# ScalarE instead of VectorE writes the normalized tile of 18 of the 21 layer norms, as x*r + (-m r)

## The chip, the cores and the metric

The kernel runs on the eight cores of one Trainium2 chip. Each core computes one quarter of the output rows of one of the two batches, and no core waits for another. The metric is the device time of the slowest core in microseconds. Each core has five engines that run their own instruction streams and meet only through semaphores: TensorE (PE, matmuls; PEld is its weight load), VectorE (DVE), ScalarE (ACT), GpSimd (POOL), and SyncE (SP), which starts the DMAs.

## The reference

Six layers act one after the other on a stream x of shape 2 x 2048 x 128, each on a normalized copy of x:

```python
def _layernorm(x, axis=-1, eps=1e-05):
    m = jnp.mean(x, axis=axis, keepdims=True)
    v = jnp.var(x, axis=axis, keepdims=True)
    return (x - m) / jnp.sqrt(v + eps)

x = x + 0.5 * _L0_ffn_ref(_layernorm(x), Wg, Wu, Wd)      # 8 experts, silu(x@wg)*(x@wu)@wd, 128 -> 512 -> 128
x = x + _L0_attn_ref(_layernorm(x), ...)                   # 16 heads of 8, rows in 4 interleaved groups
x = x + 0.5 * _L0_ffn_ref(_layernorm(x), Wg, Wu, Wd)
x = x + 0.5 * _L1_ffn_ref(_layernorm(x), ...)              # router, top 2 of 16 experts, 128 -> 64 -> 128
x = x + _L1_attn_ref(_layernorm(x), ...)                   # 8 heads of 64, one key/value head
x = x + 0.5 * _L1_ffn_ref(_layernorm(x), ...)
```

The normalization (m, v, and the normalized rows) is what the change touches. Everything else stays.

## The kernel before

A core holds its 2048 rows of x in the tile X as four groups of 512 rows; a group is four tiles of 128 rows (the partitions) by 128 channels. All layers work on the transposed group, 128 channels by 512 rows, as a pair of 16-bit tiles: XTH (the rounded value) and XTL (the rest). A product of two such pairs is three matmuls (split3, lines 315 to 317).

A layer norm of one group is a chain over four engines. VectorE takes the statistics of its four tiles (norm_stats: bn_stats L251, bn_aggr L255 into MV, with the mean in column 0). GpSimd makes r = (v + eps)^-0.5 (norm_rstd: L264 into VE, L267 into RS, both 128x4). VectorE then writes the normalized tile XN, four instructions of 128x128, each (x - m) * r (norm_apply, L278). TensorE transposes XN into bank 7 of PSUM (norm_transpose, L290). ScalarE copies that to XTH (norm_hi, L303; for layer 4 by way of XA, L298 and L301), and VectorE takes the rest into XTL (norm_lo, L309). With the six layers counted from 0, there are three sets of these tiles, or chains: f for layers 0, 1 and 3, a for layer 2, m for layers 4 and 5. In the trace the normalized tiles are XNf, XNa, XNm.

The order of every engine's instructions is written out by hand. layer0_pe, layer0_act, layer0_pool and layer0_dve loop over the same steps n = 0, 1, 2, ...; step n of the first 256 is one expert chunk of 128 hidden columns: gate matmuls (WG) and up matmuls (WU), ScalarE's silu or tanh (SG, L637 or L640), VectorE's product H (L721 or L725), ScalarE's 16-bit copy HH (L649), GpSimd's rest HL (L677), and four steps later the down matmuls (WD, which read HH and HL). Around steps 55 to 195 the attention of layer 1 is interleaved into the same loop, and from step 207 on the first mixture layer (tiles MG, MU, MD, MH, MHH, MHL, UC, GB, SGM), which runs alone from about step 256. Tables such as CF, C0 and CM say at which step of a group each piece of its norm comes: in CF statistics at 7, the normalized tile at 9, the transpose at 15 or 11; in CM at 6, 7 and 8. During the first 72 us VectorE and GpSimd also split the FFN weights (L533), and later the other weights (L398, L437).

Of the kernel before, what the change touches and what calls it, by code (L numbers as in the profile page):

```python
# [59 lines left out]
def program(nc, d):  # L60
    ctx = ExitStack()
    with ctx:  # L62
        def sb(name, shape, dt=F32, at=None):
            return (at or ctx).enter_context(nc.sbuf_tensor(name, shape, dt))
# [56 lines left out]
        class Chain:  # L121
            def __init__(self, tag):
                self.bst = sb(f"BST{tag}", [P, TG, 6])
                self.mv = sb(f"MV{tag}", [P, TG, 2])
                self.ve = sb(f"VE{tag}", [P, TG])
                self.rs = sb(f"RS{tag}", [P, TG])
                self.xn = sb(f"XN{tag}", [P, TG, C])
                self.sem = sems(f"norm_{tag}", "stats agg var rstd xn xp xthi xt" + " aff" * (tag == "m"))

# [97 lines left out]
        def chain(p):  # L227
            return chains[chain_of[p]]

        def nf(p, g):  # L230

            return {0: 0, 1: NG, 2: 0, 3: 2 * NG, 4: 0, 5: NG}[p] + g
# [13 lines left out]
        def norm_stats(v, p, g):  # L246

            r = nf(p, g)
            for i in range(TG):
                src = X[:, ds(g * TG + i, 1), :]  # L250
                nc.vector.bn_stats(chain(p).bst[:, i, :], src).then_inc(chain(p).sem["stats"], 1)  # L251
            v.wait_ge(chain(p).sem["stats"], (r + 1) * TG)
            carry_v()
            for i in range(TG):
                nc.vector.bn_aggr(chain(p).mv[:, i, :], chain(p).bst[:, i, :]).then_inc(chain(p).sem["agg"], 1)  # L255

        def norm_rstd(pool, p, g):

            r = nf(p, g)
            pool.wait_ge(chain(p).sem["agg"], (r + 1) * TG)  # L260
            carry_pool()

            once = (1.0, EPS) if p != 4 else (1.0 + EPS, EPS * EPS)
            nc.gpsimd.tensor_scalar(chain(p).ve[:, :], chain(p).mv[:, :, 1], *once, ALU.mult, ALU.add)\  # L264
                .then_inc(chain(p).sem["var"], 1)
            pool.wait_ge(chain(p).sem["var"], r + 1)
            nc.gpsimd.tensor_tensor(chain(p).rs[:, :], chain(p).ve[:, :], NHALF[:, :], ALU.pow)\  # L267
                .then_inc(chain(p).sem["rstd"], 1)

        def norm_apply(v, p, g):  # L270

            r = nf(p, g)
            v.wait_ge(chain(p).sem["rstd"], r + 1)
            if nf(p, g):
                v.wait_ge(chain(p).sem["xp"], nf(p, g))
            for i in range(TG):
                src = X[:, ds(g * TG + i, 1), :]
                nc.vector.tensor_scalar(chain(p).xn[:, i:i + 1, :], src, chain(p).mv[:, i, 0:1], chain(p).rs[:, i:i + 1],  # L278
                                        ALU.subtract, ALU.mult).then_inc(chain(p).sem["xn"], 1)
# [13 lines left out]
        def norm_hi(a, p, g, bank):  # L293

            a.wait_ge(chain(p).sem["xp"], nf(p, g) + 1)
            dst = XTH[p % 2][:, ds(g * GT, GT)]
            if p == 4:
                nc.scalar.activation(XA[:, :], PS[:, bank, :], ACT.Identity, bias=NB[:, 0:1],  # L298
                                     scale=NW[:, 0:1]).then_inc(chain(p).sem["aff"], 1)
                a.wait_ge(chain(p).sem["aff"], g + 1)  # L300
                nc.scalar.copy(dst, XA[:, :]).then_inc(chain(p).sem["xthi"], 1)  # L301
            else:
                nc.scalar.copy(dst, PS[:, bank, :]).then_inc(chain(p).sem["xthi"], 1)  # L303
# [312 lines left out]
        def layer0_act(a, s, sa):  # L616
# [7 lines left out]
            for n in range(N_STEPS):  # L624
# [4 lines left out]
                g = early_norm(n, "hi")  # L629
                if g is not None:  # L630
                    norm_hi(a, 0, g, C_BANK)
                if n < FFN_N:
                    a.wait_ge(s["gate"], n + 1)
                    if n >= 2:
                        a.wait_ge(s["prod"], n - 1)
                    if by_silu(n):
                        nc.scalar.activation(SG[:, n % 2, :], PS[:, ffn_bank(n, 0), :], ACT.Silu)\  # L637
                            .then_inc(s["silu"], 1)
                    else:
                        nc.scalar.activation(SG[:, n % 2, :], PS[:, ffn_bank(n, 0), :], ACT.Tanh, scale=0.5)\  # L640
                            .then_inc(s["tanh"], 1)
# [239 lines left out]
        def route_keep(a, s, g, off):  # L881

            a.wait_ge(s["st"], g + off + 1)
            nc.scalar.copy(S2[:, ds(g % NG * GT, GT)], PS[0:80, C_BANK, :].bitcast(F16)[:, 0:GT]).then_inc(s["s2"], 1)
# [137 lines left out]
        def moe_act(a, s, r, half, span, kv):  # L1022
# [34 lines left out]
            gi = moe_routed(r, span, KEEP[late_span(span)])  # L1057
            if gi is not None:
                route_keep(a, s, gi, 0)
            gi = moe_closing(r, span, "hi")  # L1060
            if gi is not None:
                norm_hi(a, 4, gi, C_BANK)
# [244 lines left out]
        def att1_pe(pe, s):  # L1307
# [94 lines left out]
            keep_warm(14)  # L1402
            pe.wait_ge(chain(5).sem["agg"], (nf(5, 0) + 1) * TG)
            keep_warm(22)
            pe.wait_ge(chain(5).sem["rstd"], nf(5, 0) + 1)
            keep_warm(16)
            norm_transpose(pe, 5, 0, W_BANK)
            keep_warm(18)
# [69 lines left out]
        def att1_dve(v, s):  # L1478
# [47 lines left out]
                    nc.vector.tensor_tensor(AOL[:, :], PS[:, A_BANK, :], AOH[:, :], ALU.subtract).then_inc(s["aolo"], 1)  # L1526

            v.wait_ge(s["wo"], ROUNDS)
            carry_v()
            y = PS[:, W_BANK, :].rearrange("p (t c) -> p t c", c=C)  # L1530
            for i in range(TG):
# [444 lines left out]
```

## Time and profile before

| | |
|---|---|
| time, median of 3 runs | 1084.87 us (1083.92 to 1084.96) |
| the profiled execution's own time | 1083.33 us |
| its span on the slowest core | 1081.3 us (cores 1077.4 to 1081.3) |
| PE busy | 972.1 us, 90% |
| VectorE busy | 803.6 us, 74% |
| ScalarE busy | 680.9 us, 63% |
| GpSimd busy | 638.5 us, 59% |
| mean granted TensorE clock | 0.987 (0.987 to 0.992 on the eight cores) |

The profile is of one execution on core 0. The span runs from the first to the last instruction; the device time is 2.0 us longer. Busy time counts instructions at work, with overlapping ones merged. A number in square brackets behind a row of the timeline is how long the engine had sat idle before that instruction, and behind the arrow stands what ended the idle time. The granted clock is a share of 2.4 GHz.

### The profile page before, as it was taken

The numbers are of one execution on the slowest core, as the hardware profiler recorded it, in microseconds if no ns is written. First come the engines' busy times: TensorE is split into PE (matmuls) and PEld (weight loads), VectorE is DVE, ScalarE is ACT, GpSimd is POOL, SyncE is SP. The second block draws the span as 40 slices with busy tenths as digits, with TensorE's granted clock in tenths as the row PEclk, the third lists the DMA queues.
The fourth block names the chain that finished last, engine by engine and source line by source line (L and its number), as shares of the span: only waits on it lengthen the run. The fifth ranks groups of instructions, "written<-read, shape, count | busy, mean of one in ns | idle before, by whom it ended". The sixth has DMA issues, their size and how long they took to land. (4 is left out here: it accounts for less than half of the span.)

```text
span 1081.3 us, 18033 instructions; the slowest of 8 cores (1077.4 to 1081.3 us)
## 1 busy us (share of the span) xinstructions
PE 972.1 (90%) x6266; PEld 436.4 (40%) x6266; DVE 803.6 (74%) x1427; ACT 680.9 (63%) x1154; POOL 638.5 (59%) x655
## 2 busy tenths in 40 slices
PE   5899898999998998899889999999978779999986
PEld 2344333333333333333333344444434336656672
DVE  5888767877787789788887474665558888888666
ACT  5565446666656675666566755665656448787935
POOL 3887876545544555455643356664745338787833
PEclk9999999999999999999999999999999899999999
DMA  8410000000000000000000000000000000000000
GB/s 229 135 11 1 1 1 1 1 1 2 1 1 2 1 1 2 1 1 2 1 1 1 1 2 1 1 2 1 1 0 1 6 4 4 4 6 4 2 1 11
DMA packets 16714, 12.00 MB, mean 11 GB/s; under 512 B 4304, under 2 KB 13936, under 8 KB 16624
## 3 DMA queue, kind: packets, MB, share of 16 engines
q1 hardware_dynamic: 16624, 10.85, 3.9%
q8 instruction: 50, 0.82, 0.3%
q14 instruction: 40, 0.33, 0.1%
HBM read 10.06 MB, written 0.26 MB: 10 GB/s over the span
## 5 line engine op out<-in xcount | busy, mean ns | idle before, releaser
L677 POOL TENSOR_TENSOR HL<-H,HH 128x512 f16<-128x512 f32 x256 | 296.5, 1165 | 264.5 <-ACT HH L649 262.0
L649 ACT CAST HH<-H 128x512 f16<-128x512 f32 x256 | 158.0, 617 | 19.4 <-DVE H L721 19.2
L640 ACT ACTIVATE SG<-PS 128x512 f32<-128x512 f32 x127 | 75.9, 597 | 139.6 <-PE PS L317 139.2
L1754 DVE TENSOR_REDUCE MX<-PS 128x2 f32<-128x1024 f32 x128 | 156.2, 1220 | 9.8 <-PE PS L1593 9.8
L721 DVE SCALAR_TENSOR_TENSOR H<-SG,PS 128x512 f32<-128x512 f32 x129 | 87.8, 682 | 87.2 <-PE PS L317 45.0
L709 DVE SCALAR_TENSOR_TENSOR SG<-SG,PS 128x512 f32<-128x512 f32 x127 | 87.0, 685 | 79.9 <-ACT SG L640 79.0
L637 ACT ACTIVATE SG<-PS 128x512 f32<-128x512 f32 x129 | 76.8, 595 | 104.1 <-PE PS L317 103.8
L1469 POOL TENSOR_TENSOR PL<-P,PH 128x512 f16<-128x512 f32 x100 | 118.0, 1198 | 33.2 <-ACT PH L1440 30.1
L1681 ACT ACTIVATE P<-PS 128x1024 f32<-128x1024 f32 x128 | 130.5, 1020 | 0.5
L315 PE MATMUL PS<-XTH,WU 128*128 128x512 f16 x256 | 99.1, 387 | 8.3 <-DVE H L721 4.5
L315 PE MATMUL PS<-XTH,WG 128*128 128x512 f16 x256 | 98.3, 384 | 4.2 <-DVE SG L709 2.1
L315 PE MATMUL PS<-HH,WD 128*128 128x512 f16 x256 | 97.6, 381 | 3.0 <-POOL HL L677 2.4
L316 PE MATMUL PS<-XTL,WG 128*128 128x512 f16 x256 | 98.2, 384 | 0.0
L317 PE MATMUL PS<-XTH,WG 128*128 128x512 f16 x256 | 98.2, 383 | 0.0
L317 PE MATMUL PS<-XTH,WU 128*128 128x512 f16 x256 | 97.8, 382 | 0.0
L316 PE MATMUL PS<-XTL,WU 128*128 128x512 f16 x256 | 97.7, 382 | 0.0
L316 PE MATMUL PS<-HL,WD 128*128 128x512 f16 x256 | 97.5, 381 | 0.0
L317 PE MATMUL PS<-HH,WD 128*128 128x512 f16 x256 | 97.5, 381 | 0.0
L1271 DVE TENSOR_REDUCE MX<-PS 128x1 f32<-128x512 f32 x128 | 83.7, 684 | 16.8 <-PE PS L1263 16.3
L725 DVE TENSOR_TENSOR H<-SG,PS 128x512 f32<-128x512 f32 x127 | 86.2, 679 | 6.7 <-PE PS L317 5.7
L1436 ACT ACTIVATE P<-PS 128x512 f32<-128x512 f32 x119 | 72.0, 609 | 29.6 <-PE PS L1348 29.6
L1080 POOL TENSOR_TENSOR MHL<-MH,MHH 128x512 f16<-128x512 f32 x39 | 48.9, 1257 | 43.0 <-ACT MHH L1030 29.0
(276 smaller groups left out, 2071.7 us busy)
## 6 DMA issues: line engine op xcount, KB each, us to landing
WST<-in_L_ffn_Wg SPq DMA_DIRECT2D x8, 256.0 KB, 5.5
WST<-in_L_ffn_Wu SPq DMA_DIRECT2D x8, 256.0 KB, 5.4
WST<-in_L_ffn_Wd SPq DMA_DIRECT2D x8, 256.0 KB, 7.1
X<-in_L_attn_x SPq DMA_DIRECT2D x4, 256.0 KB, 7.9
RMD<-in_L_ffn_down_proj SPq DMA_DIRECT2D x1, 512.0 KB, 9.5
QB<-Q SPq DMA_DIRECT2D x8, 64.0 KB, 1.9
RWQ<-in_L_attn_Wq SPq DMA_DIRECT2D x1, 256.0 KB, 4.5
RWO<-in_L_attn_Wo SPq DMA_DIRECT2D x1, 256.0 KB, 6.9
```

Of the source, the lines that this page charges most:

```text
L315: nc.tensor.matmul(out, w[0], x[0], start=start, stop=False, **kw)
L316: nc.tensor.matmul(out, w[0], x[1], start=False, stop=False, **kw)
L317: return nc.tensor.matmul(out, w[1], x[0], start=False, stop=stop, **kw)
L649: nc.scalar.copy(HH[:, m % 4, :], H32[:, m % 4, :]).then_inc(s["hi"], 1)
L677: nc.gpsimd.tensor_tensor(HL[:, m % 4, :], H32[:, m % 4, :], HH[:, m % 4, :], ALU.subtract).then_inc(s["h"], 1)
L709: nc.vector.scalar_tensor_tensor(out=SG[:, n % 2, :], in0=SG[:, n % 2, :], scalar=1.0, in1=PS[:, ffn_bank(n, 0), :], op0=ALU.add, op1=ALU. ...
L721: nc.vector.scalar_tensor_tensor(out=H32[:, n % 4, :], in0=SG[:, n % 2, :], scalar=2.0, in1=PS[:, ffn_bank(n, 1), :], op0=ALU.mult, op1=AL ...
L725: nc.vector.tensor_tensor(H32[:, n % 4, :], SG[:, n % 2, :], PS[:, ffn_bank(n, 1), :], ALU.mult).then_inc(s["prod"], 1)
L1271: nc.vector.reduce_max(MX1[:, u % 4, i * NG + kc:i * NG + kc + 1], PS[:, M_BANK + t % 2, :], AX.X)\
L1469: nc.gpsimd.tensor_tensor(PL[:, st % RP, :], P1[:, st % 4, :], PH[:, st % RP, :], ALU.subtract).then_inc(s["plp"], 1)
L1681: nc.scalar.activation(P32[:, slot:slot + 2, :], PS[:, S0_BANK:S0_BANK + 2, :], ACT.Exp, scale=float(D0) ** -0.5).then_inc(s["p32"], 1)
L1754: nc.vector.reduce_max(MX[:, mu % 2, first:first + TG + 1:TG], PS[:, M0_BANK:M0_BANK + 2, :], AX.X)\
```

## The change

In norm_stats VectorE now also waits, before it overwrites the statistics, until the normalized tile of the norm before on the same chain is written and GpSimd has read its means. In norm_rstd GpSimd makes two more tiles of 128x4 behind RS: NM = -m and MRS = NM * RS, so that a norm now counts its semaphore rstd by three. A new function norm_apply_act lets ScalarE write XN as Identity(RS * x + MRS), four instructions of 128x128 with a scale and a bias per partition. norm_apply on VectorE stays for the first norm of all, for the last group of layer 4, and for the one norm of layer 5. The code thus moves 18 of the 21 norms (the trace has 84 instructions of L278: 48 on XNf, 16 on XNa, 20 on XNm, four to a norm).

```diff
@@ class Chain
+                self.nm = sb(f"NM{tag}", [P, TG])
+                self.mr = sb(f"MRS{tag}", [P, TG])
@@ norm_stats
             r = nf(p, g)
+            if r:
+                v.wait_ge(chain(p).sem["xn"], r * TG)
+                v.wait_ge(chain(p).sem["rstd"], 3 * r)
@@ norm_rstd
             nc.gpsimd.tensor_tensor(chain(p).rs[:, :], chain(p).ve[:, :], NHALF[:, :], ALU.pow)\
                 .then_inc(chain(p).sem["rstd"], 1)
+            nc.gpsimd.tensor_scalar(chain(p).nm[:, :], chain(p).mv[:, :, 0], -1.0, None, ALU.mult)\
+                .then_inc(chain(p).sem["rstd"], 1)
+            pool.wait_ge(chain(p).sem["rstd"], 3 * r + 2)
+            nc.gpsimd.tensor_tensor(chain(p).mr[:, :], chain(p).nm[:, :], chain(p).rs[:, :], ALU.mult)\
+                .then_inc(chain(p).sem["rstd"], 1)
+
+        def by_act(p, g):
+            return p < 5 and (p, g) not in ((0, 0), (4, NG - 1))
+
+        def norm_apply_act(a, p, g):
+            if not by_act(p, g):
+                return
+            r = nf(p, g)
+            a.wait_ge(chain(p).sem["rstd"], 3 * r + 3)
+            if r:
+                a.wait_ge(chain(p).sem["xp"], r)
+            for i in range(TG):
+                nc.scalar.activation(chain(p).xn[:, i, :], X[:, g * TG + i, :], ACT.Identity,
+                                     bias=chain(p).mr[:, i:i + 1], scale=chain(p).rs[:, i:i + 1])\
+                    .then_inc(chain(p).sem["xn"], 1)
 
         def norm_apply(v, p, g):
+            if by_act(p, g):
+                return
             r = nf(p, g)
-            v.wait_ge(chain(p).sem["rstd"], r + 1)
+            v.wait_ge(chain(p).sem["rstd"], 3 * r + 1)
@@ layer0_act, in step n, ahead of the silu of step n
+                g = early_norm(n - 1, "apply")
+                if g is not None:
+                    norm_apply_act(a, 0, g)
+                b = ffn_closing(n - 1, "apply")
+                if b is not None:
+                    norm_apply_act(a, *ffn_next(b))
+                g = att0_closing(n - 1 - ATT_AT, "apply")
+                if g is not None:
+                    norm_apply_act(a, 2, g)
@@ moe_act, second half of step r
+            gi = moe_closing(r, span, "apply")
+            if gi is not None:
+                norm_apply_act(a, 4, gi)
...
```

The two waits that the program has on rstd elsewhere are adapted to the count by three. TensorE's order and SyncE's stay as they were.

ScalarE's order around the second norm of the kernel (layer 0, group 1; WU, WD, WG are weight copies, SG the silu, HH the 16-bit copy of H), before:

```order
L649 CAST HH<-H 128x512
L528 CAST WU<-WST 128x512
L637 ACTIVATE SG<-PS 128x512
L649 CAST HH<-H 128x512
L528 CAST WD<-WST 128x512
L637 ACTIVATE SG<-PS 128x512
L649 CAST HH<-H 128x512
```

and now:

```order
L687 CAST HH<-H 128x512
L557 CAST WU<-WST 128x512
L675 ACTIVATE SG<-PS 128x512
L687 CAST HH<-H 128x512
L557 CAST WD<-WST 128x512
L293 ACTIVATE XNf<-X,MRSf,RSf 128x128 x4
L675 ACTIVATE SG<-PS 128x512
L687 CAST HH<-H 128x512
```

The four new instructions stand ahead of the silu of step 5, so that silu and everything behind it wait for them, and they for GpSimd's MRS.

ScalarE's order around group 1 of layer 4, where the mixture layer runs alone (MHH is the 16-bit copy of its product MH, UC and SGM its two activations, XA and XTH the transposed norm), before:

```order
L1052 ACTIVATE SGM<-PS,BGA 128x512
L1030 CAST MHH<-MH 128x512
L1036 ACTIVATE UC<-PS,BU 128x512
L1041 ACTIVATE UC<-UC,MOST 128x512
L1052 ACTIVATE SGM<-PS,BGA 128x512
L298 ACTIVATE XA<-PS,NB,NW 128x512
L301 CAST XTH<-XA 128x512
```

and now:

```order
L1090 ACTIVATE SGM<-PS,BGA 128x512
L293 ACTIVATE XNm<-X,MRSm,RSm 128x128 x4
L1068 CAST MHH<-MH 128x512
L1074 ACTIVATE UC<-PS,BU 128x512
L1079 ACTIVATE UC<-UC,MOST 128x512
L1090 ACTIVATE SGM<-PS,BGA 128x512
L327 ACTIVATE XA<-PS,NB,NW 128x512
L330 CAST XTH<-XA 128x512
```

Here the new instructions stand ahead of the copy MHH and of four more instructions that came before the norm's own XA.

VectorE's order around group 2 of layer 3 (step 233), before:

```order
L1124 SCALAR_TENSOR_TENSOR MH<-UC,GB 128x512
L721 SCALAR_TENSOR_TENSOR H<-SG,PS 128x512
L278 TENSOR_SCALAR XNf<-X,MVf,RSf 128x128 x4
L1106 TENSOR_SCALAR UC<-PS,BU 128x512
L721 SCALAR_TENSOR_TENSOR H<-SG,PS 128x512
```

The third row of it is gone, and the others close up.

## Rows read from the trace of the kernel before

**Rows 1.** The page: busy time, share of the span, instructions of each engine.

```profile
PE 972.1 (90%) x6266; PEld 436.4 (40%) x6266; DVE 803.6 (74%) x1427; ACT 680.9 (63%) x1154; POOL 638.5 (59%) x655
```

**Rows 2.** VectorE's writes of XNf: the tile's view (ns min/median/max).

```profile
L278 DVE TENSOR_SCALAR XNf<-X,MVf,RSf x48: 332/562/2161, 6.7 to 807.8; 128x128 f32<-128x128 f32 x48
```

**Rows 3.** Timeline, 23 to 31 us: start, duration, instruction [idle before].

```profile
23.16 1.43 POOL L267 TENSOR_TENSOR RSf<-VEf,NHALF 128x4 f32<-128x4 f32 x1
...
23.67 0.61 ACT L528 CAST WD<-WST 128x512 f16<-128x512 f32 x1
...
24.56 4.94 POOL L677 TENSOR_TENSOR HL<-H,HH 128x512 f16<-128x512 f32 x4
...
25.11 0.60 ACT L637 ACTIVATE SG<-PS 128x512 f32<-128x512 f32 x1 [0.83 <-PE PS L317]
...
25.77 0.39 PE L315 MATMUL PS<-HH,WD 128*128 128x512 f16 x1
...
26.18 4.50 DVE L278 TENSOR_SCALAR XNf<-X,MVf,RSf 128x128 f32<-128x128 f32 x4
...
30.79 0.63 PE L290 MATMUL PS<-ID,XNf 128*128 128x128 f32 x4 [2.26 <-issue]
```

**Rows 4.** Windows, 32 to 35.5 us: busy time by engine, then the granted clock.

```profile
32.00:35.50 3.50, 3.50 (x10) 1.18 (x9) 1.93 (x2) 2.46 (x5) 2.31 (x2) 0.51 1.08 345
```

**Rows 5.** Timeline of PE: the transposes of groups 2 and 3 of layer 0.

```profile
50.65 0.63 PE L290 MATMUL PS<-ID,XNf 128*128 128x128 f32 x4 [2.01 <-issue]
...
68.10 0.63 PE L290 MATMUL PS<-ID,XNf 128*128 128x128 f32 x4 [1.28 <-issue]
```

**Rows 6.** Timeline, 726 to 732 us: step 233.

```profile
726.22 4.24 DVE L278 TENSOR_SCALAR XNf<-X,MVf,RSf 128x128 f32<-128x128 f32 x4
...
731.17 0.39 PE L315 MATMUL PS<-XTH,MU 128*128 128x512 f16 x1 [2.41 <-DVE UC L1106]
```

**Rows 7.** Windows, 731 to 735.6 us, the same columns.

```profile
731.00:735.60 4.60, 4.43 (x13) 1.68 (x14) 2.00 (x4) 0.52 (x2) 0.00 (x0) 0.63 0.00 0
```

**Rows 8.** Groups by line: ScalarE's nearest kinds, and GpSimd's smallest.

```profile
L637 ACT ACTIVATE SG<-PS 128x512 f32<-128x512 f32 x129 | 76.8, 595 | 104.1 <-PE PS L317 103.8
...
L298 ACT ACTIVATE XA<-PS,NB,NW 128x512 f32<-128x512 f32 x4 | 3.1, 777 | 10.4 <-PE PS L290 10.4
...
L1071 ACT CAST V<-PS 128x256 f16<-128x256 f32 x4 | 1.5, 374 | 5.4 <-PE PS L317 5.4
...
L264 POOL TENSOR_SCALAR VEf<-MVf 128x4 f32<-128x4 f32 x12 | 2.3, 193 | 0.8
```

**Rows 9.** Timeline, 821 to 826 us: group 1 of layer 4.

```profile
821.65 1.04 POOL L267 TENSOR_TENSOR RSm<-VEm,NHALF 128x4 f32<-128x4 f32 x1
...
822.56 0.62 ACT L1030 CAST MHH<-MH 128x512 f16<-128x512 f32 x1 [2.78 <-DVE MH L1124]
...
823.87 0.39 PE L315 MATMUL PS<-MHH,MD 128*128 128x512 f16 x1 [1.78 <-POOL MHL L1080]
...
825.46 0.78 ACT L298 ACTIVATE XA<-PS,NB,NW 128x512 f32<-128x512 f32 x1 [0.37 <-PE PS L290]
```

**Rows 10.** Timeline, 806 to 809 us: group 3 of layer 3.

```profile
806.14 1.94 DVE L278 TENSOR_SCALAR XNf<-X,MVf,RSf 128x128 f32<-128x128 f32 x4 [0.91 <-POOL RSf L267]
...
806.50 0.72 ACT L1041 ACTIVATE UC<-UC,MOST 128x512 f32<-128x512 f32 x1
...
808.19 1.09 PE L290 MATMUL PS<-ID,XNf 128*128 128x128 f32 x4 [2.59 <-issue]
```

**Rows 11.** Timeline of PE: the first norm of layer 1.

```profile
108.74 0.39 PE L315 MATMUL PS<-HH,WD 128*128 128x512 f16 x1 [1.38 <-POOL HL L677]
```

**Rows 12.** Timeline, 314 us: ACT and PE beside the first norm of layer 2.

```profile
314.35 0.60 ACT L640 ACTIVATE SG<-PS 128x512 f32<-128x512 f32 x1 [1.51 <-PE PS L317]
...
314.51 0.39 PE L1587 MATMUL PS<-QA,KA 32*128 32x512 f16 x2 [0.20 <-DVE MX L1754]
```

**Rows 13.** Timeline of PE: behind group 3 of layer 2, group 1 of 3.

```profile
645.61 0.39 PE L315 MATMUL PS<-XTH,WU 128*128 128x512 f16 x1 [1.12 <-DVE H L721]
```

More of the change, by code:

```diff
@@ L1404, in att1_pe @@
             keep_warm(22)
-            pe.wait_ge(chain(5).sem["rstd"], nf(5, 0) + 1)
+            pe.wait_ge(chain(5).sem["rstd"], 3 * nf(5, 0) + 1)
             keep_warm(16)
@@ L1528, in att1_dve @@
             v.wait_ge(s["wo"], ROUNDS)
+            v.wait_ge(chain(4).sem["rstd"], 3 * NG)
             carry_v()
```

## The prediction

> **What bounds the kernel now.** I read the page's busy times first. PE is at work for 90% of the span, and no other engine for more than 74% [rows 1]. So the end is set by TensorE, and a change that leaves its matmuls alone can only win or lose time where TensorE stands still or runs at half clock. The second view is the table of windows, which shows where that is: the first 50 us, the hand-overs between groups, and the last mixture steps. The third is PE's timeline, read for numbers in square brackets; the fourth is what VectorE did in those gaps.
>
> VectorE's four writes of a normalized tile turn out to be far from equal. Of the 48 on XNf the quickest takes 332 ns, the middle one 562, the slowest 2161 [rows 2]. In the timeline four of them last 4.50 us while GpSimd works through four HL back to back in 4.94 us [rows 3]: one write for each GpSimd instruction, as if each had to let one pass. At the quickest rate four would be done in 1.33 us. TensorE's transposes wait for the fourth write, and the idle time in front of them ends with it: 26.18 + 4.50 = 30.68, and PE goes on at 30.79 after 2.26 us of idleness. (The label "issue" hides this; the times show it.)
>
> The Trainium skill has the mechanism, in "SBUF — State Buffer", section "Who interferes with whom": VectorE in a two-port mode and GpSimd take one shared pair of ports under an exclusive lock, the loser is blocked for a whole instruction, and ScalarE has ports of its own. The trace agrees on the first half (332 against 2161 ns); that ScalarE is exempt no row here shows for this form, and by the opposite the time would be that of the third rival.
>
> **What is removed.** Five places where PE waits, at once or by one step, for VectorE's writes.
> - Group 1 of layer 0: 2.26 us [rows 3]. The gap is followed by 3.5 us at a granted clock of 0.51 in which PE is busy throughout [rows 4], the lower level (1.2 GHz) instead of 2.4; the work in it would take about half as long, so 3.5 x 0.49 = 1.7 us more.
> - Groups 2 and 3: 2.01 and 1.28 us [rows 5]. The clock held behind these.
> - Group 2 of layer 3: four writes last 4.24 us, VectorE's next instruction UC starts only then, and PE stands 2.41 us for it [rows 6]. Then come 4.6 us at 0.63 [rows 7], so 4.6 x 0.37 = 1.7 us more.
>
> Sum: 2.26 + 1.7 + 2.01 + 1.28 + 2.41 + 1.7 = 11.4 us. It needs PE to find nothing else late. The next inputs behind the first gap are the silu and HH, treated below, and the weights, which are on chip steps before their use.
>
> **What is added on ScalarE.** No row shows a 128x128 activation with two operands per partition. From [rows 8]: 595 ns for 512 columns and 374 for 256, so 0.86 ns a column, and 264 ns for 128; XA, with both operands, costs 182 ns more than the plain form, which makes 446. UC from SBUF with one operand lasts 720 [rows 10], 34 more than 595 + 91, so I add 30 for the source. Neighbours overlap by 0.1 us (SG at 25.11 for 0.60, the next at 25.61). Four take 4 x 0.48 - 0.3 = 1.6 us; as the overlap may be larger for short ones I use 1.5. Bounds: 0.76 us (four plain ones) and 2.8 us (four of XA's 777 less the overlap). 18 norms make 27 us on an engine that is busy for 63%. A rule of the skill speaks against the move: "ScalarE: Activation LUTs", section "Rules for kernel authors", wants adds and multiplies on VectorE. By that page's prices (186 ns, 93 for each pointer operand, 0.833 a column, 93 of overlap) four cost an estimated 1.58 us against VectorE's 1.33; the sum would hardly change, since what counts here is VectorE's 4.5.
>
> **What is added on GpSimd.** Two instructions of 128x4, by the smallest kind 193 ns each, with a hand-over between them: 0.45 us a norm (0.39 at least, 0.7 at most). ScalarE's tile waits for the second, and the HL behind them too. At 25.77 PE's down matmul starts as the first HL of the four ends (24.56 + 1.2), so this is paid in full; the same at 108.74, where PE waits for HL [rows 11] in a stretch in which GpSimd has no pause. At groups 2 and 3 of layer 0 I count 0.2 each. Together 1.3 us lost.
>
> **What ScalarE's queue does.** In order, the four writes now hold the silu behind them.
> - Group 1 of layer 0: ScalarE is free at 24.28, MRS is there at 23.16 + 1.43 + 0.45 = 25.04, the tile at 26.5. SG moves from 25.11 to 26.5. The gate matmuls two steps on need it (two banks alternate here), at 28.6 at the earliest. The transposes come at 28.5. Hidden, as at groups 2 and 3.
> - In the attention stretch there are four hand-overs with eight norms. There ScalarE idles 1.51 us before SG at 314.35 [rows 12] and more elsewhere; the tile fits. In three of them PE waits 0.20 us for VectorE's maximum behind the first of the two tiles [rows 12]: 0.6 us won.
> - Near 640 us two norms follow each other. The second tile waits for an MRS that comes late on GpSimd, and SG behind it, but VectorE no longer holds H behind its writes. Of the 1.12 us that the up matmul waited for H [rows 13] I give back half: 0.6 us won (bounds 1.1 won, 1 lost).
> - Group 3 of layer 3: the tile stands behind UC, which ends at 806.50 + 0.72 = 807.2; so it is done at 808.7, where VectorE had it at 808.08 [rows 10]. 0.6 us lost. Bounds: 0 and 1.9.
> - Group 1 of layer 4, the worst: RS is ready at 822.69 and MRS at 823.14; the tile ends at 824.6. But MHH began at 822.56, after 2.78 us in which ScalarE had nothing to do, and four more instructions stood behind it and ahead of XA [rows 9]. They move by 2.05 us, of which 0.37 was idle: 1.7 us lost, where MHL is already waited for. Bounds: 0.5 and 3.
> - Group 2 of layer 4: the tile comes 1 us earlier than from VectorE, MHH 1.5 us later; 0.1 won. Group 0 is hidden by PE's work.
>
> **Sum.** -11.4 + 1.3 - 0.6 - 0.6 + 0.6 + 1.7 - 0.1 = -9.1 us. The profiled execution took 1083.33 us, which gives 1074.2. The median of the runs lies 1.54 us above it, so I predict 1075.8 us, 0.8% faster. What VectorE saves in busy time (72 writes, at the middle duration 40 us) is for the most part no gain.
>
> **Rivals.**
> 1. The stalls move. ScalarE's wait for MRS and its 1.5 us make silu or HH late in the same places, and the clock sinks once more behind a shorter gap. For it: ScalarE now takes part in every step, and both clock losses hang on single gaps. Against: ScalarE idles 0.83 us before SG in a step [rows 3], so lateness is worked off. Without the two clock terms (3.4 us), and 1 us lost near 640 us instead of 0.6 won: 1075.8 + 3.4 + 1.6 = 1080.8.
> 2. Slower: the place in ScalarE's queue is the price. Each of 18 norms holds silu, Exp and HH by 1.5 us and by the wait for GpSimd; where PE has no slack it loses the excess. With 1 us at each of 18: 1084.87 + 18 + 1.3 - 11.4 = 1092.8. It decides from 0.56 us a norm, (11.4 - 1.3) / 18. For it: group 1 of layer 4. Against: rows 12.
> 3. The change doesn't do what it says: ScalarE's writes too are held by GpSimd, 4.5 us at the same places. Then PE's transposes wait as before, and only the costs stay: 1084.87 + 1.3 + 0.6 + 1.7 = 1088.5. Against: ScalarE's UC at 806.50, from SBUF to SBUF, kept its 720 ns beside VectorE and GpSimd [rows 10].
> 4. No change: SG or HL stands just behind VectorE in each gap, so that only the 3.6 us of costs are won back: 1084.9.
>
> **Numbers.** The forecast holds at 0.61, the first rival at 0.22, the second at 0.07, the third at 0.03, the fourth at 0.07. The forecast's own range: with 0.76 us for a tile, and nothing lost in the mixture layer, 1072; with the upper bounds of both costs in ScalarE's queue (1.3 us more each) and 0.7 us for GpSimd's pair (0.7 more in all), 1079. For 8 in 10 I reach to 1071.5 below and past the first rival to 1083. Differences under 0.2% (2.2 us) can't be told from none. Faster: 0.61 + 0.22 = 0.83, same: 0.07, slower: 0.10.
>
> **What would show it.** XN on ScalarE at 0.4 to 0.5 us each, whatever GpSimd does. PE's bracketed idle before the transposes near 30, 50 and 67 us gone, and a clock of 1.0 from 26 us on; no gap and a full clock at what was 731. A later MHH and XA at group 1 of layer 4. Wrong it would be if SG's new lateness ends PE's waits in the first 70 us, if the clock is low there all the same, or if the attention stretch (200 to 600 us) grows longer.

## The result and the profile after

The changed kernel takes 1081.5 us (median of seven runs; 1080.23 us the fastest). Three of the seven ran at a lower clock on one die (1176 to 1198 us), and all ratios in this document leave such runs of either kernel out. Against the kernel before on the same chip the ratio is 0.9957, 95% interval 0.9945 to 0.9969, so the change won 4.7 us (3.4 to 6.0), about half of the 9.1 us that the forecast counted. The profiled execution took 1081.5 us.

The page of the changed kernel, which answers to [rows 1]:

```profile
span 1079.8 us, 18094 instructions; the slowest of 8 cores (1073.4 to 1079.8 us)
PE 974.9 (90%) x6266; PEld 438.3 (41%) x6266; DVE 757.7 (70%) x1355; ACT 707.3 (66%) x1226; POOL 649.3 (60%) x697
```

VectorE lost 46 us of busy time and ScalarE gained 26, and that says nothing about the time, since PE bounds the kernel in both. PE's line hardly moved. What did move is its idle time and its clock, place by place.

ScalarE's writes in the tile's view (ns min/median/max), on the slowest core, 3, against [rows 2]:

```profile
L293 ACT ACTIVATE XNf<-X,MRSf,RSf x44: 479/485/508, 24.2 to 801.3; 128x128 f32<-128x128 f32 x44
```

From 332 to 2161 ns the spread has shrunk to 479 to 508, whatever GpSimd does beside it. The third rival is out. Four writes take 1.65 us (forecast 1.5).

The timeline of the slowest core around group 1 of layer 0, which answers to [rows 3]:

```profile
22.23 1.46 POOL L272 TENSOR_TENSOR RSf<-VEf,NHALF 128x4 f32<-128x4 f32 x1
23.68 0.22 POOL L274 TENSOR_SCALAR NMf<-MVf 128x4 f32<-128x4 f32 x1
23.99 0.20 POOL L277 TENSOR_TENSOR MRSf<-NMf,RSf 128x4 f32<-128x4 f32 x1
24.14 4.96 POOL L715 TENSOR_TENSOR HL<-H,HH 128x512 f16<-128x512 f32 x4
24.22 1.66 ACT L293 ACTIVATE XNf<-X,MRSf,RSf 128x128 f32<-128x128 f32 x4 [0.86 <-POOL MRSf L277]
25.78 0.57 ACT L675 ACTIVATE SG<-PS 128x512 f32<-128x512 f32 x1
25.81 0.39 PE L344 MATMUL PS<-HH,WD 128*128 128x512 f16 x1 [2.55 <-POOL HL L715]
...
30.10 0.60 PE L319 MATMUL PS<-ID,XNf 128*128 128x128 f32 x4
```

The transposes of L319 have no bracket: PE no longer waits for the tile, as forecast. But the down matmul at 25.81 waits 2.55 us for the first HL. The same core in the kernel before, PE alone:

```profile
24.91 0.39 PE L315 MATMUL PS<-HH,WD 128*128 128x512 f16 x1 [1.58 <-POOL HL L677]
29.94 0.63 PE L290 MATMUL PS<-ID,XNf 128*128 128x128 f32 x4 [2.27 <-issue]
```

One gap of 2.27 us went, another grew from 1.58 to 2.55, and behind it the clock fell. At groups 2 and 3 there was no such wait before; now there is one in each, in the changed kernel:

```profile
44.16 0.39 PE L344 MATMUL PS<-HH,WD 128*128 128x512 f16 x1 [0.51 <-POOL HL L715]
60.82 0.39 PE L344 MATMUL PS<-HH,WD 128*128 128x512 f16 x1 [0.51 <-POOL HL L715]
```

From the start of one matmul to the start of the next this is 0.67 us more than where nothing waits.

In the window behind the first of these waits PE was busy throughout (busy time by engine, then the granted clock):

```profile
26.50:29.90 3.40, 3.40 (x10) 1.20 (x9) 0.75 (x2) 1.99 (x4) 3.40 (x4) 0.50 0.95 310
```

A granted clock of 0.50 is the lower level, 1.2 GHz; such a stretch is called a low stretch below. The forecast had expected a full clock here.

Which core one reads matters for that. The kernel before, in the windows 20 to 31 and 31 to 53 us on core 0 (the core of [rows 4]), and then in the second of them on core 3; behind the busy times the clock:

```profile
20.00:31.00 11.00, 7.31 (x26) 2.88 (x27) 10.91 (x32) 4.47 (x8) 7.83 (x8) 0.84 0.90 244
31.00:53.00 22.00, 19.99 (x89) 8.96 (x88) 17.07 (x29) 14.25 (x27) 17.48 (x16) 0.92 0.41 126
...
31.00:53.00 22.00, 20.00 (x96) 9.21 (x94) 18.92 (x30) 16.24 (x32) 18.80 (x18) 1.00 0.37 105
```

Core 0 had one low stretch near 22 us and one near 32; six cores had theirs near 48, behind the gap of group 2; core 3 had none. In the changed kernel six of the eight cores have one between 20 and 30 us (the clock of that window is 0.84 on five of them and 0.69 on core 7) and none has one from there to 90 us. On three of the six, cores 2 to 4, it begins at 26.3 to 26.5 us, behind the wait for HL; on the other three at 20.5 to 22.0 us, ahead of that wait. The early kind stands in the kernel before too (core 0) and in nearly every run below. The other kind goes with the pair: low stretches that begin between 25.6 and 27.6 us stand on two to five cores in each of the six kernels in which GpSimd's pair is ahead of HL in layer 0 (the changed one, e2, e3, e4, e6, e7), and on no core in the seven others.

At group 2 of layer 3 everything went as forecast. PE is busy without a pause up to 726 us, and its clock holds there and behind (the up matmul of the mixture, which waited 2.41 us in [rows 6], stands at 725.79 here):

```profile
721.00:726.00 5.00, 5.00 (x24) 2.29 (x24) 2.11 (x4) 3.90 (x9) 5.00 (x5) 1.00 0.01 3
726.00:731.00 5.00, 4.55 (x23) 2.04 (x21) 3.79 (x5) 3.02 (x7) 3.30 (x3) 1.00 0.00 0
```

In the mixture steps, PE and ScalarE of core 0 (the core of [rows 9, 10]), PE's waits first:

```profile
798.88 0.85 PE L319 MATMUL PS<-ID,XNf 128*128 128x128 f32 x4 [3.26 <-issue]
810.08 0.39 PE L344 MATMUL PS<-MHH,MD 128*128 128x512 f16 x1 [0.58 <-POOL MHL L1121]
815.21 0.39 PE L344 MATMUL PS<-MHH,MD 128*128 128x512 f16 x1 [2.79 <-POOL MHL L1121]
```

```profile
814.09 1.65 ACT L293 ACTIVATE XNm<-X,MRSm,RSm 128x128 f32<-128x128 f32 x4 [4.50 <-POOL MRSm L277]
815.64 0.60 ACT L1068 CAST MHH<-MH 128x512 f16<-128x512 f32 x1
```

The wait before the transposes of group 3 of layer 3 grew from 2.59 to 3.26 us, as forecast (0.6). At group 1 of layer 4 the wait for MHL (the rest of MH, made by GpSimd) grew from 1.78 to 2.79 us.

**The account by stretches.** TensorE issues the same 6266 matmuls in the same order in both kernels, so the time between the same two matmuls can be compared. The table gives the mean over the eight cores of the change against the kernel before, in us, one profiled execution each; stretches by the times of the kernel before, the last one up to the last matmul. The last column is the timed result, (ratio - 1) x 1084.9. The runs e1 to e11 are those of the next section.

| kernel | to 90 us | 90-130 | 130-580 | 580-720 | 720-745 | 745-905 | rest | sum | timed |
|---|---|---|---|---|---|---|---|---|---|
| changed | -4.4 | +0.6 | +0.5 | -0.4 | -4.0 | +3.9 | 0.0 | -3.8 | -4.7 |
| e1 one norm | +0.2 | 0.0 | 0.0 | 0.0 | -4.0 | +1.9 | 0.0 | -1.9 | -3.8 |
| e2 no mixture | -4.2 | +0.6 | +0.5 | -0.4 | -4.0 | +1.6 | 0.0 | -5.9 | -7.9 |
| e3 GpSimd only | -3.2 | +0.6 | +5.8 | -0.4 | -2.0 | +3.3 | +1.9 | +6.1 | +4.2 |
| e4 early norms | -3.8 | 0.0 | +0.7 | 0.0 | -0.8 | +0.6 | 0.0 | -3.3 | -4.7 |
| e5 pair behind HL | -6.3 | +0.6 | +2.6 | -0.4 | -4.0 | +5.1 | 0.0 | -2.4 | -3.8 |
| e6 selected | -3.9 | 0.0 | +0.6 | -0.4 | -4.0 | -0.7 | 0.0 | -8.3 | -11.3 |
| e7 warm gap | -3.5 | +0.6 | +0.3 | -0.4 | -4.0 | +0.3 | 0.0 | -6.6 | -8.8 |
| e8 mixture only | +0.2 | 0.0 | +0.2 | 0.0 | -0.2 | +4.0 | 0.0 | +4.2 | +3.0 |
| e9 selected, behind | -6.4 | 0.0 | +0.2 | -0.4 | -4.0 | +0.7 | 0.0 | -9.9 | -13.0 |
| e10 the same, warm | -6.6 | 0.0 | 0.0 | -0.4 | -4.0 | +0.7 | 0.0 | -10.3 | -12.9 |
| e11 short HL | -7.4 | 0.0 | +0.5 | 0.0 | -0.8 | +0.6 | 0.0 | -7.1 | -8.5 |

A sum and a timed result differ by some 1 to 3 us, because the one is a mean over cores in one execution and the other the slowest core over several. The stretches are for finding places; the verdicts rest on the ratios.

### The profile page after: what moved, and what is told of

The parts are those of the page before. It is cut to its first block and busy times, and to the rows that moved or that the text cites. A ratio compares the mean times of both kernels' runs of the same rounds, so it can differ in the third digit from the quotient of the medians.

```text
span 1079.8 us, 18094 instructions; the slowest of 8 cores (1073.4 to 1079.8 us)
## 1 busy us (share of the span) xinstructions
PE 974.9 (90%) x6266; PEld 438.3 (41%) x6266; DVE 757.7 (70%) x1355; ACT 707.3 (66%) x1226; POOL 649.3 (60%) x697
## 5 line engine op out<-in xcount | busy, mean ns | idle before, releaser
L715 POOL TENSOR_TENSOR HL<-H,HH 128x512 f16<-128x512 f32 x256 | 299.6, 1177 | 249.5 <-ACT HH L687 247.0
```

The costliest lines, as they stand in the source:

```text
L715: nc.gpsimd.tensor_tensor(HL[:, m % 4, :], H32[:, m % 4, :], HH[:, m % 4, :], ALU.subtract).then_inc(s["h"], 1)
```

## The experiments

The diffs are against the changed kernel unless said otherwise. Where a norm has no GpSimd pair (the two instructions that make NM and MRS), its semaphore counts one instead of three. VectorE's two new waits in norm_stats stay in all of e1 to e10; up to 720 us, where nothing else is changed in e1, they cost at most 0.2 us.

**e1: one norm.**

```diff
-            return p < 5 and (p, g) not in ((0, 0), (4, NG - 1))
+            return (p, g) == (3, 2)
```

> Only one norm, group 2 of layer 3, is written by ScalarE; the other 20 stay on VectorE, and GpSimd makes its two extra instructions for this norm alone. Theory A (the gain at this place is a stall of PE plus the stretch at half clock behind it, as the two profiles show: all 8 cores gained 3.9 to 4.2 us between 720 and 745 us, core 4, where no low stretch stood before, 1.0): 4 us less than before, 1081 us. Theory B (a low stretch of the clock that is avoided here comes back later, so that only the stall of 2.6 us is won): 1082.4 us. Theory C (the slowest core is decided in the mixture steps, and what was won before them is lost there again): over 1084 us.

Measured: ratio 0.9965 (0.9951 to 0.9979), 3.8 us less. By time A (4 us less) and B (2.6 us less) can't be told apart, as the interval reaches from 2.3 to 5.3 us less; C is out. The stretches can: 720 to 745 us gains the full 4.0 us, as in the changed kernel, and 745 to 905 us loses 1.9, although nothing in it was changed. So the local reading of A is right and B's return of the loss is there too. (For core 4, which the expectation credits with 1.0 us, the same comparison gives 2.6 us, B's stall alone.) Core 3, PE's waits in the mixture steps, the kernel before first, e1 second (its line numbers are higher):

```profile
805.89 1.09 PE L290 MATMUL PS<-ID,XNf 128*128 128x128 f32 x4 [2.59 <-issue]
821.59 0.39 PE L315 MATMUL PS<-MHH,MD 128*128 128x512 f16 x1 [1.81 <-POOL MHL L1080]
```

```profile
803.52 1.09 PE L331 MATMUL PS<-ID,XNf 128*128 128x128 f32 x4 [2.59 <-issue]
814.96 0.39 PE L356 MATMUL PS<-MHH,MD 128*128 128x512 f16 x1 [0.99 <-POOL MHL L1133]
819.76 0.39 PE L356 MATMUL PS<-MHH,MD 128*128 128x512 f16 x1 [2.46 <-POOL MHL L1133]
```

The gap of 2.59 us is the same, and the clock falls near it in both. In the kernel before it stays low for 6.8 us, on all cores; these are steps in which PE comes to wait for MHL, on GpSimd, and a slower PE only comes later to that wait. In e1 it is low for 3.4 us on five cores of eight; there PE comes to MHL 1 us too early, waits longer at the next one, and then has another 3.4 us at the lower level, in work for which it waits for nobody. Windows of core 3 on these low stretches, before and e1:

```profile
804.40:811.20 6.80, 5.31 (x19) 2.48 (x20) 4.89 (x10) 2.81 (x5) 1.37 (x2) 0.50 0.01 2
```

```profile
820.30:823.70 3.40, 3.40 (x12) 1.74 (x10) 2.29 (x5) 1.58 (x3) 1.54 (x3) 0.50 0.01 2
```

**e2: no mixture norms.**

```diff
-            return p < 5 and (p, g) not in ((0, 0), (4, NG - 1))
+            return p < 4 and (p, g) not in ((0, 0), (3, 3))
```

> The changed kernel with group 3 of layer 3 and all groups of layer 4 back on VectorE, and GpSimd's two extra instructions left out for them; 14 norms stay on ScalarE. Theory A (between 790 and 905 us the changed kernel lost 3.5 us on the middle core, 2.1 to 7.0 over the 8 cores, because MHH and XA stand behind the four writes in ScalarE's queue, and the clock sinks behind the new gaps): 3 to 4 us less than the changed kernel, 1078 us. Theory B (the loss there is only the clock, which falls at other points because everything comes 8 us earlier): no difference from the changed kernel, 1081.5 us, with PE's stall before MHH at 815 us gone all the same.

Measured: 0.9927 (0.9914 to 0.9940), 1077.5 us, and so 3.3 us less than the changed kernel by the two ratios. Theory A, with B's part beside it: the stretch 745 to 905 us still loses 1.6 us against the kernel before, as in e1. Taking the four norms away gave back 3.9 - 1.6 = 2.3 us of the 3.9.

**e3: GpSimd's pair alone.** All norms on VectorE, the pair made for 18 norms and not read.

```diff
         def by_act(p, g):
-            return p < 5 and (p, g) not in ((0, 0), (4, NG - 1))
+            return False
```

> The kernel before, with all norms on VectorE, plus the two extra instructions of GpSimd (-m and -m r, which nothing reads) at the 18 norms. Theory A (GpSimd's pair is what costs: the down matmul waits for an HL that comes 0.45 us later, and longer where VectorE's work now falls beside it; 0.97 us at group 1 of layer 0, 0.67 at groups 2 and 3, 0.6 at 101 to 109 us in the changed kernel's profile): 2 to 3 us more than before, 1087.5 us. Theory B (the later HL in the changed kernel comes from ScalarE's writes, which hold silu and HH; GpSimd's pair costs the 0.45 us once or twice): 1085 to 1086 us. Each would show in PE's idle time before the down matmul at about 25, 46 and 64 us.

Measured: 1.0039 (1.0025 to 1.0054), 4.2 us more. Both theories put it too low. In the first 130 us the waits that A names are all there (PE waits 2.55 us at 25.5, and stands 0.67 and 0.68 us longer at the down matmuls of groups 2 and 3), so these come from the pair and not from ScalarE's writes. Yet the first 90 us are 3.2 us shorter than in the kernel before. Core 3, VectorE and then PE's transposes:

```profile
23.79 0.68 DVE L574 TENSOR_TENSOR WU<-WST,WU 128x512 f16<-128x512 f32 x1
24.39 4.52 DVE L319 TENSOR_SCALAR XNf<-X,MVf,RSf 128x128 f32<-128x128 f32 x4
...
29.01 0.63 PE L331 MATMUL PS<-ID,XNf 128*128 128x128 f32 x4 [0.71 <-issue]
```

and VectorE in the kernel before:

```profile
24.13 1.27 DVE L533 TENSOR_TENSOR WU<-WST,WU 128x512 f16<-128x512 f32 x1
25.33 4.51 DVE L278 TENSOR_SCALAR XNf<-X,MVf,RSf 128x128 f32<-128x128 f32 x4
```

The later HL lets VectorE's cast of WU go first. The cast takes 0.68 instead of 1.27 us, the four writes, as slow as before, start 0.94 us earlier, and PE's gap before the transposes shrinks from 2.27 to 0.71 us; at groups 2 and 3 it shrinks by 1.3 and 1.4 us. So of the 4.4 us that the changed kernel wins to 90 us the pair alone wins 3.2, and with ScalarE's writes it is 1.2 more. At step 233, too, e3 wins 2.0 us: PE's wait for UC is 0.56 us shorter, and no core's clock falls behind it.

The loss is in the attention stretch, VectorE of core 3, then PE:

```profile
307.66 2.82 DVE L319 TENSOR_SCALAR XNf<-X,MVf,RSf 128x128 f32<-128x128 f32 x4
```

```profile
306.07 0.39 PE L356 MATMUL PS<-XTH,WG 128*128 128x512 f16 x1 [1.19 <-DVE SG L759]
311.13 0.39 PE L356 MATMUL PS<-XTH,WG 128*128 128x512 f16 x1 [1.13 <-DVE SG L759]
```

Core 3 in the kernel before:

```profile
308.88 1.40 DVE L278 TENSOR_SCALAR XNf<-X,MVf,RSf 128x128 f32<-128x128 f32 x4
```

```profile
307.30 0.39 PE L315 MATMUL PS<-XTH,WG 128*128 128x512 f16 x1 [0.72 <-DVE SG L709]
```

The four writes took half as long, and the second of the two waits was not there. The pair shifts the next HL, two of the four writes (1.12 and 1.26 us, the others 0.34) now fall beside an HL, and SG behind them is late: 1.3 us of PE at each of three hand-overs. The changed kernel does not pay this, since its writes are on ScalarE. It does pay the first wait, which is the same 1.19 us there (0.72 before). So in the attention stretch ScalarE's writes repair most of what GpSimd's pair breaks, and no gain is left over. Behind 905 us, where nothing is changed, e3 loses another 1.9 us, on all eight cores, and there the start is a collision too. VectorE of core 3, before and in e3:

```profile
990.69 0.42 DVE L1522 TENSOR_TENSOR AO<-OT,RC 128x256 f32<-128x256 f32 x1
```

```profile
995.19 1.14 DVE L1575 TENSOR_TENSOR AO<-OT,RC 128x256 f32<-128x256 f32 x1 [0.42 <-POOL OT L1516]
```

Before, AO starts 0.06 us ahead of GpSimd's next PL; in e3 it starts 0.30 us behind it, lasts 1.14 instead of 0.42 us, and the next row maxima (MX) come late for PE. Why it starts later is not settled.

**e4: the early norms.**

```diff
-            return p < 5 and (p, g) not in ((0, 0), (4, NG - 1))
+            return p == 0 and g > 0
```

> Only groups 1 to 3 of layer 0 are written by ScalarE, with GpSimd's pair for them alone. Theory A (what the changed kernel had won by 100 us stays won: 4.1 us on the middle core, 3.9 to 6.8 but for one core with 2.2): 1081 us. Theory B (the low stretch of the clock of these first 70 us is not avoided but moved from behind the transposes to behind the down matmul of group 1, near 26 us, and so only the stalls count; 2.4 + 2.2 + 1.4 us less 2.3 us of GpSimd's share): 1081.8 us on the clock's part unchanged. Theory C (the early gain is eaten by a low stretch that comes up in the mixture steps instead): 1083 us or more.

Measured: 0.9957 (0.9942 to 0.9971), 4.7 us less, as A and B say; C is out. These three norms alone win as much as all 18 do. In this profile, too, the low stretch is near 26 us on five cores and near 21 us on another. The 0.8 us between 720 and 745 us come with no change there: PE still waits 2.42 us for UC on every core, but its clock falls behind this wait on three cores only, where it fell on seven in the kernel before. So a part of the clock's share at step 233 can be won, or lost, by a shift alone; e11 has the same 0.8 us.

**e5: the pair behind HL.** GpSimd's loop of the dense steps, and ScalarE's; the norms of layers 1 and 3 are moved in the same way (left out here), those of layers 2 and 4 are not:

```diff
-                    norm_rstd(pool, 0, g)
+                    norm_rstd(pool, 0, g, pair=False)
...
                     nc.gpsimd.tensor_tensor(HL[:, m % 4, :], H32[:, m % 4, :], HH[:, m % 4, :],
                                             ALU.subtract).then_inc(s["h"], 1)
+                if g is not None:
+                    norm_pair(pool, 0, g)
...
                     nc.scalar.copy(HH[:, m % 4, :], H32[:, m % 4, :]).then_inc(s["hi"], 1)
+                g = early_norm(n - 1, "apply")
+                if g is not None:
+                    norm_apply_act(a, 0, g)
```

> The changed kernel with one order altered for the norms of the dense steps: GpSimd makes -m and -m r behind the HL of that step instead of ahead of it, and ScalarE writes XN behind HH instead of ahead of the silu. The layer 2 and layer 4 norms stay as in the changed kernel. Theory A (the pair delays HL and the writes delay the silu; PE waits for these at 25, 42, 59 and 101 to 109 us: 1.0 + 0.7 + 0.7 + 0.6 us, and the low stretch of the clock near 26 us follows from the first): these waits go, 3 us less than the changed kernel and up to 1.7 more if the low stretch goes too, 1078 us, and PE's idle time before the transposes stays near zero. Theory B (the tile now comes too late, as MRS is ready 1.2 us later and HH stands ahead: the old wait before the transposes is back): no gain or a loss, 1081 to 1084 us.

Measured: 0.9965 (0.9952 to 0.9978), 3.8 us less than before, no gain over the changed kernel. By the time B, by the places A. Core 3:

```profile
25.37 0.39 PE L362 MATMUL PS<-HH,WD 128*128 128x512 f16 x1 [1.58 <-POOL HL L733]
...
28.06 0.60 PE L337 MATMUL PS<-ID,XNf 128*128 128x128 f32 x4
```

The wait for HL is back at the 1.58 us of the kernel before, the transposes wait for nothing, six of eight cores keep a full clock from 20 to 31 us, and the first 90 us gain 1.9 us more than in the changed kernel. All of it and more is lost later. Between 130 and 580 us it is 2.2 us: the writes of layer 1's norms, behind HH, now hold the next silu or Exp, and PE has two new waits of 0.3 and 0.4 us at each of three hand-overs and one of 1.0 near 437 us, behind which the clock falls on five cores; 0.5 us are won back at each. In 745 to 905 us it is 1.2. So the new order is good for layer 0 and bad for layer 1.

**e6: six selected norms.**

```diff
-            return p < 5 and (p, g) not in ((0, 0), (4, NG - 1))
+            return (p == 0 and g > 0) or (p, g) in ((3, 1), (2, 3), (3, 2))
```

> Six norms on ScalarE, those at which the profile shows a gain: groups 1 to 3 of layer 0, group 3 of layer 2 and group 1 of layer 3 (near 640 us), group 2 of layer 3. All others as in the kernel before, without GpSimd's pair. Theory A (each place has its own price, and they add: against the run without the mixture norms, the 0.6 us at 101 to 109 us and 0.2 us in the attention stretch come back): 1 us less than that run, 1076.5 us. Theory B (the time of the mixture steps depends on where the low stretches of the clock fall in them, and this moves by more than 1 us for reasons that have nothing to do with these norms): anywhere from 1075 to 1080 us, with the same PE waits as expected before 790 us.

Measured: 0.9896 (0.9882 to 0.9910), 1074.55 us, 11.3 us less than before and faster than both kernels. Up to 745 us it is as A says: the 0.6 us at 90 to 130 comes back. The rest is B: the stretch 745 to 905 us, with the same code as in e2, takes 2.2 us less. The second low stretch near 816 us, which six of e2's eight cores have, is on none of these.

**e7: a filled gap.** In e2, between the claim of the bank and the wait for the tile:

```diff
             claim_c(pe, chain(p).sem["xt"], nf(p, g) + 1)
+            if (p, g) == (3, 3):
+                for _ in range(30):
+                    nc.tensor.matmul(PS[:, C_BANK, 0:P], ID16[:, :], ID16[:, :], start=True, stop=True)
```

> The run without the mixture norms, plus 30 matmuls of 128 columns ahead of the transposes of group 3 of layer 3, where PE stands still for 2.6 us just before its clock falls near 800 us; they do nothing else. Theory A (in 790 to 905 us the low stretches decide: 114.2 to 116.0 us where the first lasts 6.8 us, 117 and more where one of 3.4 is followed by a second behind the wait for MHL; with the gap filled the first does not come): 1 to 2 us less than that run, 1076 us. Theory B (PE is not the bound of these steps, MHH and MHL on ScalarE and GpSimd are, and a clock that stays up only makes PE wait longer for them): no change, 1077.5 us, with PE idle longer before MHH and MD near 812 and 817 us.

Measured: 0.9919 (0.9901 to 0.9938), against e2's 0.9927 unclear. Both theories hold in part. Core 3, where the clock is 1.00 from 798 to 822 us:

```profile
798.36 0.66 PE L331 MATMUL PS<-ID,XNf 128*128 128x128 f32 x4 [0.87 <-DVE XNf L319]
809.37 0.39 PE L356 MATMUL PS<-MHH,MD 128*128 128x512 f16 x1 [1.11 <-POOL MHL L1136]
814.13 0.39 PE L356 MATMUL PS<-MHH,MD 128*128 128x512 f16 x1 [2.42 <-POOL MHL L1136]
```

With the gap filled no core's clock falls near 800 us, and only one falls near 816. The stretch takes 1.2 us less than in e2. But PE waits longer for MHL (1.11 us, where e2 had 0.65), so most of what a full clock saves before 809 us is spent in waiting. What it is worth lies behind the waits.

**e8: the mixture norms alone.**

```diff
-            return p < 5 and (p, g) not in ((0, 0), (4, NG - 1))
+            return (p, g) in ((3, 3), (4, 0), (4, 1), (4, 2))
```

> Only group 3 of layer 3 and groups 0 to 2 of layer 4 are written by ScalarE. Theory A (their own price is 2.4 us, as the two runs with and without them differ in 790 to 905 us, by MHH and XA that come late): 2.4 us more than before, 1087.3 us. Theory B (the price comes up only together with a low stretch that has moved because all came earlier; here nothing ahead of 790 us has moved): 1085 to 1086 us.

Measured: 1.0028 (1.0015 to 1.0041), 3.0 us more. Theory A: they are a loss by themselves. By the stretch it is 4.0 us, with nothing changed ahead of it, and so all of the changed kernel's 3.9 and not e2's 2.3.

**e9 and e10: e6 with e5's order, without and with e7's matmuls.** The diffs are those above, together.

> The six selected norms on ScalarE, and for those of the dense steps GpSimd's pair behind HL and ScalarE's writes behind HH. Theory A (the two edits act at different places and add: in the changed kernel the new order won 2.6 us more in the first 90 us, on the mean of the cores, and lost it only later, where the layer 2 and layer 4 norms stand): 2 to 3 us less than the run with the six norms alone, 1072 us. Theory B (what is won early is given back whatever stands later, as low stretches of the clock that did not come near 26 us come at 400 us or in the mixture steps): 1074.5 us, with the early 2.6 us still there in the profile.

> The same plus the 30 matmuls that fill PE's gap ahead of the transposes of group 3 of layer 3. Theory A (a low stretch near 800 us costs the time that it halves): 1 us less than without them. Theory B (the steps behind it are bound by MHH and MHL): no difference; PE waits longer before MHH and MD.

Measured: 0.9880 (0.9861 to 0.9899), 1072.8 us, and 0.9881 (0.9862 to 0.9899), 1073.2 us. The early 2.5 us (2.7 in e10) are there in both profiles, and the attention stretch, with layer 1's norms on VectorE, takes nothing back. The steps from 745 to 905 us take 1.3 us back, so e9 is 1.7 us below e6 by the ratios (the intervals overlap), just under theory A's 2 to 3. The filled gap adds nothing to that: theory B of e10.

**e11: a short HL.** In the kernel before, GpSimd's loop of the dense steps. This kernel leaves out most of a small term: in fifteen steps 511 of the 512 columns of HL are not computed.

```diff
+            nc.gpsimd.memset(HL[:, 1:4, :], 0.0)
...
+                    cols = 1 if 0 < n < 26 and (n - 2) % 8 in (0, 1, 2, 3, 4) else GT
-                    nc.gpsimd.tensor_tensor(HL[:, m % 4, :], H32[:, m % 4, :], HH[:, m % 4, :],
+                    nc.gpsimd.tensor_tensor(HL[:, m % 4, 0:cols], H32[:, m % 4, 0:cols], HH[:, m % 4, 0:cols],
```

> The kernel before with all norms on VectorE, but in layer 0, in the five steps around the writes of groups 1 to 3, GpSimd makes HL for one column instead of 512 (the other columns stay as they were, so a small term of the product is wrong there). It leaves VectorE nothing to collide with. Theory A (VectorE's writes are slow only beside GpSimd's instructions): the four XN take 1.1 to 1.4 us instead of 4.5, 4.5 and 3.8, PE's idle time before the transposes (2.4, 1.3, 1.4 us) goes, and so does the wait for the first HL (1.7 us); 6 to 8 us less than before with the clock, 1078 us. Theory B (they are slow by themselves or by the DMAs and weight casts of this stretch): XN stays near 4.5 us and only the wait for HL goes, 1083 us.

Measured: 0.9922 (0.9908 to 0.9937), 8.5 us less. Theory A. Core 3, in the place of [rows 3]:

```profile
24.47 0.47 POOL L679 TENSOR_TENSOR HL<-H,HH 128x1 f16<-128x1 f32 x3
25.50 1.95 DVE L278 TENSOR_SCALAR XNf<-X,MVf,RSf 128x128 f32<-128x128 f32 x4
26.17 1.19 POOL L533 TENSOR_TENSOR WD<-WST,WD 128x512 f16<-128x512 f32 x1
```

Four writes in 1.95 us instead of 4.50. Three take 0.34 us, the fourth 1.18, and this is the one beside GpSimd's cast of WD, which still has its full size. The 8.5 us hold more than the writes: the wait for the first HL is gone too (1.7 us on this core).

## Why the forecast came out too low, step by step

**Right.** VectorE's writes are slow for GpSimd's sake (e11), ScalarE's are not (479 to 508 ns), and PE's waits before the three sets of transposes and for UC at step 233 are gone. The Trainium skill's rule ("SBUF — State Buffer", "Who interferes with whom"), an exclusive lock between VectorE and GpSimd with ScalarE on ports of its own, is borne out on both halves. The prediction's estimate for ScalarE from the prices of the Trainium skill ("ScalarE: Activation LUTs", "What ACT_TABLE_LOAD costs") is added up wrongly: 4 x 479 - 3 x 93 ns are 1.64 us, not 1.58, and the trace has 1.65. Group 2 of layer 3 gave 4.0 us of the 4.1 forecast, the gap and the clock behind it, though e4 has 0.8 of them with no change there. Near 640 us 0.4 came of 0.6, and group 3 of layer 3 cost PE the forecast 0.6.

By stretches the forecast had -6.0 to 130 us, -0.6 to 580, -0.6 to 720, -4.1 to 745 and +2.2 to 905; the profile has -3.8, +0.5, -0.4, -4.0 and +3.9. Three steps failed.

**The clock behind group 1 (a term of 1.7 us).** It was read from core 0, the only one of the eight with a low stretch at 32 us, and it was taken as gone with the gap. In the changed kernel a low stretch comes behind the wait for HL on three cores of eight, and earlier on three more. On the three this is the first rival's mechanism, in the place where the forecast had excluded it. Core 0, which had two low stretches (at 22 and 32 us) and now has none, gained 6.8 us in the first 90 us; core 3, which had none and now has one, 2.2. The prediction's "the clock held" behind group 2 was likewise true of cores 0 and 3 only.

**GpSimd's pair (+1.3 us).** The pair itself was sized right: on core 3 HL starts 0.44 us later, at 24.14 instead of 23.70. What was mis-sized is its effect on PE. The first HL now starts beside VectorE's two-operand cast of WU and takes 1.62 us instead of 1.15 (1.61 or 1.62 on all eight cores), so PE waits 0.97 us longer, not 0.45. At groups 2 and 3 it is 0.67 each, not 0.2, and at 101 to 109 us 0.6. Together 2.9 us. In the attention stretch, where the forecast counted on 0.6 us won, PE wins the 0.2 us at VectorE's maximum and pays 0.47 before it, at the gate matmul, at each of three hand-overs; e3 has this same wait, so it too is the pair's. The forecast had priced a GpSimd instruction by its duration and asked who waits behind it, but not beside whose work everything behind it now falls. e3 puts the whole pair at 4.2 us where the writes stay on VectorE.

**The mixture steps (+2.2 us).** Taking the four norms away gave 2.3 us (e2), close to the term, though by another way at group 1 of layer 4: MHH came late, and PE had no wait behind it; it waited for an MHL of GpSimd that stood behind RSm and the pair. But the same four norms alone cost 4.0 us (e8), and these steps lose 1.6 to 1.9 us with no change in them at all (e1, e2): PE comes out of step 233 with other times of low clock, and in a stretch bound by MHL such a stretch is either hidden or paid. The shares do not add up, and they are not constant. With the same code it was +1.6 in e2 and -0.7 in e6. What decides where the low stretches fall there was not settled. That they carry a good part of the difference rests on e7 and on the clock records: over the 56 cores of the seven kernels with the same instructions here (before, e1, e2, e4, e6, e9, e11) the stretch from 745 to 905 us took 158.0 to 163.5 us with 6.8 to 23.9 us of low clock, the longer the more of it (correlation 0.79; a fitted 0.24 us for each us of low clock, where 0.5 would be lost if all of it were paid).

So the measured 1081.5 lies in the range, next to the first rival's 1080.8 and 5.7 us above the forecast. The larger chance stood on the wrong one of the two. The first rival's own price list (both clock terms lost, 1.6 us near 640 us) was wrong as well: step 233's clock term was won, and the loss came from GpSimd and from the mixture steps.

## What to carry over

An instruction that is moved to an idle engine for the sake of a port can bring helpers with it: here two of 0.2 us, on the engine at the other end of the lock, cost 4.2 us by themselves (e3, where the writes stayed on VectorE). Put them behind what the bounding engine waits for, where that holds up nothing else (e9 against e5), and look at what then falls beside what. Move only the instances that the timeline shows PE to wait for: six norms of 18 gave 11.3 us where all 18 gave 4.7, and with the helpers behind HL 13.0 (not all of this is the choice: against e2, whose 14 norms gave 7.9, the six are 3.4 us better, and 2.2 of these lie in steps with the same code). A clock loss that is read behind a gap on one core should be looked up on all cores before it enters a sum, and be counted in full only if all of them show it; and even then a shift may undo it, as at step 233 in e4, where the same wait brought it on three cores instead of seven.

## What was unexpected of the hardware

- The collision of VectorE and GpSimd works both ways and by order of start: HL beside VectorE's cast of WU took 1.62 us instead of 1.15 where it started second, and VectorE's cast 1.27 us instead of 0.68 where that did.
- A shift of 0.4 us in GpSimd's queue doubled the time of four VectorE writes that it does not feed (1.40 to 2.82 us in e3), and near 24 us the same shift spared VectorE a collision and took 1.56 us off a gap of PE.
- The same instructions between 745 and 905 us took from 0.7 us less to 1.9 us more than in the kernel before, and the time goes with how long in them the granted clock was at its lower level (correlation 0.79 over 56 cores).
